# A split of 319 and 247 tokens, one tile that makes keys only, and three tiles with half their queries' scores, in an eight-core transformer kernel

**Profile.** One profiled execution on the slowest core, in us unless ns is written; L12 is line 12 of the kernel. 1 busy time (PEld: TensorE's weight loads), 2 busy tenths in 40 slices (PEclk: granted clock), 3 DMA queues, 4 the chain that ended last, 5 costly groups with the idle time before them and its releaser, 6 DMA issues.

```text
span 519.8 us, 11609 instructions; the slowest of 8 cores (515.0 to 519.8 us)
## 1 busy us (share of the span) xinstructions
PE 461.0 (89%) x3886; PEld 317.8 (61%) x3886; DVE 394.7 (76%) x968; ACT 401.1 (77%) x787; POOL 251.2 (48%) x229
## 2 busy tenths in 40 slices
PE   3899989647799999999999999999999999999974
PEld 2464335314466767767667667677667676776753
DVE  4747784385788898798898798788889889879632
ACT  1435563224589899999999999999999989999874
POOL 2000000034765665666576576576576566566500
PEclk9988899876899999999999999999999999999996
DMA  6555000000000000600000600042001500000000
GB/s 164 176 202 204 1 1 1 0 0 0 1 5 9 2 2 2 195 17 5 2 1 2 206 9 2 3 160 54 4 0 60 147 1 3 1 2 2 1 1 15
DMA packets 21285, 21.60 MB, mean 42 GB/s; under 512 B 7278, under 2 KB 19180, under 8 KB 20332
## 3 DMA queue, kind: packets, MB, share of 16 engines
q1 hardware_dynamic: 20796, 20.41, 12.8%
q10 hardware_dynamic: 432, 0.46, 0.3%
HBM read 20.67 MB, written 0.20 MB: 40 GB/s over the span
## 4 chain that ended last, share of the span: by engine, by line
PE 49%; DVE 32%; issue 14%; ACT 2%; DMA 1%; POOL 1%; DVEq 1%; SPq 0%; ACTq 0%; POOLq 0%
PE ps L344 10%; PE ps L598 6%; PE ps L421 5%; PE ps L469 5%; PE ps L525 5%; PE ps L550 5%; DVE small L1067 5%; DVE small L1127 4%; PE ps L618 3%; DVE arena L1042 2%; PE ps L432 2%; PE ps L450 2%; DVE small L1120 2%; DVE arena L1053 2%; DVE small L1060 2%
## 5 line engine op out<-in xcount | busy, mean ns | idle before, releaser
L344 PE MATMUL ps<-ident,arena 128*128 128x128 f32 x588 | 99.9, 291 | 37.1 <-DVE arena L1155 14.2
L344 PEld LDWEIGHTS ps<-ident,arena 128*128 128x128 f32 x588 | 68.6, 145 | 72.3 <-DVE arena L1155 22.3
L469 PE MATMUL ps<-wqkvb,arena 128*128 128x512 f32 x160 | 82.2, 617 | 5.3 <-issue 3.4
L1275 POOL TENSOR_TENSOR arena<-arena,small 128x512 f32<-128x512 f32 x40 | 41.8, 1045 | 82.2 <-DVE small L1120 82.2
L1268 POOL TENSOR_TENSOR arena<-arena,small 128x512 f32<-128x512 f32 x40 | 51.1, 1296 | 41.6 <-DVE small L1085 41.6
L1247 POOL TENSOR_TENSOR arena<-tabb,scl 128x256 f32<-128x256 f32 x20 | 14.8, 738 | 97.6 <-PE ps L344 97.6
L1255 POOL TENSOR_TENSOR arena<-arena 128x512 f32<-128x512 f32 x40 | 50.4, 1276 | 12.5 <-DVE arena L1043 12.5
L525 PEld LDWEIGHTS ps<-KT,QTz 128*64 128x64 f32 x1280 | 42.1, 142 | 19.7 <-ACT QTz L777 16.1
L1261 POOL TENSOR_TENSOR arena<-arena 128x512 f32<-128x512 f32 x40 | 50.8, 1270 | 4.4 <-DVE arena L1053 4.4
L550 PE MATMUL ps<-arena 64*128 64x256 f32 x320 | 47.7, 420 | 3.5 <-ACT arena L790 3.2
L777 ACT ACTIVATE QTz<-ps 64x512 f32<-64x512 f32 x80 | 47.3, 591 | 4.5 <-PE ps L344 3.6
(11 more groups left out here) (129 smaller groups left out, 927.6 us busy)
## 6 DMA issues: line engine op xcount, KB each, us to landing
wqkvb<-in_L_ffn_Wqkv SPq DMA_DIRECT2D x6, 1536.0 KB, 9.4
wob<-in_L_ffn_Wo SPq DMA_DIRECT2D x6, 512.0 KB, 9.1
w1b<-in_L_ffn_W SPq DMA_DIRECT2D x6, 341.0 KB, 3.1
arena<-const_own_mask SPq DMA_DIRECT2D x1, 1216.0 KB, 9.1
arena<-in_L_attn_x SPq DMA_DIRECT2D x4, 256.0 KB, 7.8
w2b<-in_L_ffn_W SPq DMA_DIRECT2D x12, 64.0 KB
tabb<-const_rotary SPq DMA_DIRECT2D x1, 512.0 KB, 8.9
arena<-in_L_wmod ACTq DMA_DIRECT2D x1, 384.0 KB, 6.9
```

What stands on the lines that cost most here:

```text
L344: return nc.tensor.transpose(o, i, ident[0:n, 0:n])
L469: return mm(o, xs[e % 2][:, W:], wqkvb[:, w:w + 512], start=True, stop=True)
```

**Starting point.**

| what | value |
|---|---|
| time, median of 3 runs | 521.26 us (520.54 to 521.81) |
| the profiled execution's own time | 521.69 us |
| its span, slowest core (core 0) | 519.8 us |
| spans of the eight cores | 515.0 to 519.8 us |
| TensorE matmul busy | 461.0 us, 89% |
| ScalarE busy | 401.1 us, 77% |
| VectorE busy | 394.7 us, 76% |
| GpSimd busy | 251.2 us, 48% |
| chain that ended last | TensorE 49%, VectorE 32%, issue 14% |
| mean granted clock of TensorE, die 0 and die 1 | 0.956 and 0.962 |

**Computes.**

```python
def shift_tokens(t):
    a, s = jnp.split(t, 2, -1)
    s = jnp.pad(s, ((0, 0), (1, 0), (0, 0)))[:, :-1]
    return jnp.concatenate([a, s], -1)
...
def attn_layer(x, Wqkv, qs, ksc, Wo):
    qkv = x @ Wqkv
    q, k, v = jnp.split(qkv, 3, -1)
    q = l2norm(sh(q)) * qs
    k = l2norm(sh(k)) * ksc
    q = q * cos * scale + rotate_half(q) * sin * scale
    k = k * cos * inv + rotate_half(k) * sin * inv
    return local_attention(q, k, v) @ Wo   # each window sees itself and the one before
...
for i in range(DEPTH):          # 6
    x = attn_layer(shift_tokens(x), Wqkv[i], q_scale[i], k_scale[i], Wo[i]) + x
    x = ffn_layer(shift_tokens(x), ln_g[i], ln_b[i], W1[i], b1[i], W2[i], b2[i]) + x
```

**Change tried.**

`FIRST_CORE` goes from 305 to 319, so the other cores own 247 tokens instead of 249. The number of tiles stays 20. Three lists are made from the number of queries that a layer still has to give: `KEYS_ONLY` holds tile 4 (the first of layer 1), `UPPER_HALF` holds tiles 4, 11, 14 and 17 (the first of layers 1, 3, 4 and 5). For tile 4 only what makes keys is left: input, key projection, squares and norms, rotation, transposes, storing. For tiles 11, 14 and 17 the score matmuls, the storing of transposed queries, the mask addition, maximum, subtraction, exponential, sum, reciprocal and product are done for the upper block of 64 queries alone; the projections, the transposes, the values, the output and the feed-forward stay whole. The same operations on all other tiles are written with one more dimension. Semaphore counts leave out tile 4 where it has no such work. Two memsets are added at the start of GpSimd.

```diff
-FIRST_CORE = 305
+FIRST_CORE = 319
...
+QUERIES = [max(FIRST_CORE, OTHERS + 1 + LOOK_BACK * (L - 1 - l)) for l, t in TILES]
+KEYS_ONLY = [e for e in range(E) if QUERIES[e] <= P * (OT - 1 - TILES[e][1])]
+UPPER_HALF = [e for e in range(2, E) if QUERIES[e] <= P * (OT - TILES[e][1]) - P // 2]
...
+        of_keys = ("a_xs t_pk0 t_pk1 a_sqk0 a_sqk1 v_kk0 v_kk1 v_ssk0 v_ssk1 v_nx a_lnq a_rsq v_rs g_kr0 g_kr1 v_kn0 v_kn1 "
+                   "t_trk0 t_trk1 a_kcar0 a_kcar1 a_KT0 a_KT1 g_tab").split()
             if e >= 0:
-                eng.wait_ge(S[name], min(e, E - 1) + 1)
+                eng.wait_ge(S[name], sum(1 for i in range(min(e, E - 1) + 1) if name in of_keys or i not in KEYS_ONLY))
...
+        def asked(e):
+            return live(e) and e not in KEYS_ONLY
+        def blocks(e):
+            return slice(1, 2) if e in UPPER_HALF else slice(0, 2)
+        def by_block(ap, e):
+            return ap.rearrange("p (a w k) -> p a w k", a=PR // 2, w=2)[:, :, blocks(e), :]
+        def per_block(ap, e):
+            return ap.rearrange("p (a w) -> p a w", w=2)[:, :, blocks(e)]
+        def spread(ap, e):
+            return per_block(ap, e)[:, :, :, None].broadcast_to([P, PR // 2, 2 - blocks(e).start, NK])
...
             def queries(e, h):
-                if live(e):
+                if asked(e):
...
                     for p in range(PR // 2):
-                        for w in range(4):
+                        for w in range(2 * blocks(e).start, 4):
...
                     for r in range(2):
-                        last = A(Qz[DH * r:DH * r + DH, :, :, r, :], q4[DH * r:DH * r + DH], ACT.Copy)
+                        w = 2 * blocks(e).start
+                        last = A(Qz[DH * r:DH * r + DH, :, w:, r, :], q4[DH * r:DH * r + DH, :, w:], ACT.Copy)
...
-                    A(half_of(pr, e, h), half_of(sm, e, h), ACT.Exp).then_inc(S["a_ex%d" % h], 1)
+                    A(by_block(half_of(pr, e, h), e), by_block(half_of(sm, e, h), e), ACT.Exp).then_inc(S["a_ex%d" % h], 1)
...
-                    V.tensor_reduce(smax[:, 8 * h:8 * h + 8], groups(half_of(sm, e, h)), AX.X, ALU.max)\
+                    V.tensor_reduce(per_block(smax[:, 8 * h:8 * h + 8], e), by_block(half_of(sm, e, h), e), AX.X, ALU.max)\
...
-                    s_ = groups(half_of(sm, e, h))
-                    G.tensor_tensor(s_, s_, smax[:, 8 * h:8 * h + 8][:, :, None].broadcast_to([P, H // 2, NK]),
-                                    ALU.subtract).then_inc(S["g_sub%d" % h], 1)
+                    s_ = by_block(half_of(sm, e, h), e)
+                    G.tensor_tensor(s_, s_, spread(smax[:, 8 * h:8 * h + 8], e), ALU.subtract).then_inc(S["g_sub%d" % h], 1)
...
+            G.memset(smax, 0.0)
+            G.memset(nq_x, 1.0)
```

More of the change, by code:

```diff
@@ L854, in _ @@
                 ffn_normed(n - 3)
-                if live(n - 3):
+                if asked(n - 3):
                     nc.scalar.preload_act_table_set(GELU_SET)
@@ L1110, in masked_scores @@
                     o = tile(e) * 2 * NK
[L1111 to L1114, removed]
+                    n = 2 - blocks(e).start
+                    V.tensor_tensor(by_block(half_of(sm, e, h), e), by_block(sc[h], e),
+                                    maskb[:, o:o + 2 * NK].rearrange("p (w k) -> p w k", w=2)[:, None, blocks(e), :]
+                                    .broadcast_to([P, PR // 2, n, NK]), ALU.add).then_inc(S["v_ms%d" % h], 1)
             def score_maxima(e, h):
-                if live(e):
+                if asked(e):
                     need(dve, "v_ms%d" % h, e)
                     need(dve, "g_sub%d" % h, e - 1)
-                    V.tensor_reduce(smax[:, 8 * h:8 * h + 8], groups(half_of(sm, e, h)), AX.X, ALU.max)\
+                    V.tensor_reduce(per_block(smax[:, 8 * h:8 * h + 8], e), by_block(half_of(sm, e, h), e), AX.X, ALU.max)\
                         .then_inc(S["v_mx%d" % h], 1)
             def inverse_sums(e, h):
-                if live(e):
+                if asked(e):
                     need(dve, "a_ex%d" % h, e)
                     need(dve, "g_pn%d" % h, e - 1)
-                    link(V.tensor_reduce(rsum[:, 8 * h:8 * h + 8], groups(half_of(pr, e, h)), AX.X, ALU.add))
-                    V.reciprocal(rinv[:, 8 * h:8 * h + 8], rsum[:, 8 * h:8 * h + 8]).then_inc(S["v_ri%d" % h], 1)
+                    r_ = per_block(rsum[:, 8 * h:8 * h + 8], e)
+                    link(V.tensor_reduce(r_, by_block(half_of(pr, e, h), e), AX.X, ALU.add))
+                    V.reciprocal(per_block(rinv[:, 8 * h:8 * h + 8], e), r_).then_inc(S["v_ri%d" % h], 1)
             def attention_residual(e):
-                if live(e):
+                if asked(e):
                     need(dve, "t_out0", e)
@@ L1185, in result @@
             def result(e):
-                if live(e) and layer(e) == L - 1:
+                if asked(e) and layer(e) == L - 1:
                     need(dve, "v_xa", e)
@@ L1271, in scores_below_max @@
             def scores_below_max(e, h):
-                if live(e):
+                if asked(e):
                     need(pool, "v_mx%d" % h, e)
-                    s_ = groups(half_of(sm, e, h))
-                    G.tensor_tensor(s_, s_, smax[:, 8 * h:8 * h + 8][:, :, None].broadcast_to([P, H // 2, NK]),
-                                    ALU.subtract).then_inc(S["g_sub%d" % h], 1)
+                    s_ = by_block(half_of(sm, e, h), e)
+                    G.tensor_tensor(s_, s_, spread(smax[:, 8 * h:8 * h + 8], e), ALU.subtract).then_inc(S["g_sub%d" % h], 1)
             def probabilities(e, h):
-                if live(e):
+                if asked(e):
                     need(pool, "v_ri%d" % h, e)
-                    p_ = groups(half_of(pr, e, h))
-                    G.tensor_tensor(p_, p_, rinv[:, 8 * h:8 * h + 8][:, :, None].broadcast_to([P, H // 2, NK]),
-                                    ALU.mult).then_inc(S["g_pn%d" % h], 1)
+                    p_ = by_block(half_of(pr, e, h), e)
+                    G.tensor_tensor(p_, p_, spread(rinv[:, 8 * h:8 * h + 8], e), ALU.mult).then_inc(S["g_pn%d" % h], 1)
             pool.wait_ge(t_x2T, 1)
```

**Effect.** The kernel now needs 0.88% less time.

| | before | after |
|---|---|---|
| median, 10 runs each on one chip | 521.98 us (520.54 to 522.39) | 517.11 us (516.47 to 518.86) |
| ratio | | 0.9912, 95% interval 0.9900 to 0.9924 |
| span of the slowest core | 519.8 us (core 0) | 515.5 us (core 4) |

The kernel became faster by 4.9 us, about a third of the 13.8 us that were forecast, and the time lies outside the range. In some executions one die or both show a lower granted clock and the time is several per cent longer; the medians and ratios of the experiments leave these out, and experiments 5 and 6, where nearly all were of this kind (528.9 and 528.7 us, beside 531.7 us for the kernel before), are read from passes on cores at full clock.

A forecast was written before the change was run, and what follows sets the result against it. The prediction took TensorE to set the pace, VectorE close behind. It summed 10 us from tile 4 and 4.2 from the half tiles to 14.2, less a few tenths: 13.8 us gained, 507.4 us, range 503.5 to 512.0.

The forecast's parts named there:

- TensorE sets the pace: From about 140 us to the end, TensorE, busy 18.1 us of each 19.1 us step, sets the pace, VectorE close behind.
- TensorE loses 14.8 us of matmuls: Tile 4 keeps 2.0 us of key projection and 1.3 us of transposes, so TensorE loses about 14.8 us over three steps.
- With tile 4's work gone, VectorE and ScalarE hold three passes at 16.5, 14 and 14.5 us instead of 19.1, so 10 us are won.: Three steps around tile 4: the other engines' busy times bound them, and 10 us of the possible 12 are credited.
- Three upper-half tiles give 1.4 us each, because the wait for the layer norm shrinks too.: Tiles 11, 14, 17: half the score matmuls, four reductions and two mask additions go, L1155 wait shrinks; 4.2 us in all.
- Less regular access patterns and the split cost a few tenths.: Full tiles: less regular access patterns take a few tenths off the 14.2 us gain; the split itself moves little.
- The strongest way to a slower kernel: the clock falls.: Three thinned steps: idle TensorE's clock falls to 0.6, 39.6 us of matmuls take 66, kernel ends near 526 us; slower 0.02.

The follow-up runs named there:

- experiments 5 and 6: Changed kernel with, in 5, TensorE alone keeping all tile 4's work: 528.9 us; in 6, matmuls given back, tile 3's normalisation earlier, ScalarE's roots later: 528.7 us.

**Why the prediction was wrong.**

The direction was right. The size was wrong by a factor of nearly three: 13.8 us forecast, 4.9 us measured (ratio 0.9912, 0.9900 to 0.9924). Tile 4 is the tile that makes keys only, a pass is one step of the software pipeline (one per tile), and passes 3 to 6 hold all of tile 4's work.

**Main cause.** Taking tile 4's 14.8 us of matmuls away did not shorten the chains through the other engines that those matmuls had been hiding. Over the four passes that hold tile 4's work, core 0 went from 75.6 to 73.1 us; TensorE was busy 72.24 us before and 60.90 after, and idle 3.4 us before and 12.2 after. So of about 14.8 us of matmuls, 2.5 us became shorter passes, 8.8 us new idle time, and the rest, about 3.5 us, was taken up by the remaining matmuls at a lower clock. One of these chains shows it by itself: from the last output matmuls to the transpose that waits for the layer norm it takes 5.96 us before and 5.94 after, and TensorE's wait at its end went from 0.60 to 2.51 us. With 1.5 us of the missing matmuls given back to TensorE in that wait, on old data, the pass took 16.3 us as without them.

**Second cause: the clock.** After the gaps TensorE's granted clock fell to 0.5, which is 1.2 of 2.4 GHz, for two stretches of 3.4 us on seven cores and of 6.8 us on core 4, the slowest, whose four passes took 74.6 us. With 4.9 us of matmuls given back in the gaps the kernel had a ratio of 0.9885 (0.9859 to 0.9911) to the kernel before on the same chip, and the four passes took 71.0 us on the cores whose clock stayed up, against 73.1 with two stretches of 3.4 us: the clock cost 2.1 us there. The same stream of instructions took 17.9 us in pass 5 on the cores at full clock and 19.4 us on those with one low stretch. The Trainium skill, TensorE: Matmul & The Clock Gate, Part 1, has a block that sets this clock by how busy TensorE has been, and the Terms of that page put the penalty at the throttled time times (1 - K/N), which for 3.4 us at half clock is an estimate of 1.7 us. The trace agrees for this stretch with 1.5 us; for the two of the changed kernel the same working gives 3.4 us, and 2.1 us were measured.

Point by point:

- *TensorE sets the pace.* Right for the kernel before. With all of tile 4's work left on TensorE and taken from the other engines, the four passes took 74.7 us, 0.9 less than before, at full clock. In the changed kernel it is the waits between the engines that set passes 4 and 5.
- *TensorE loses 14.8 us of matmuls.* Right: with 4.9 us of them given back and the clock at full, it was busy 62.3 us, so 57.4 without them and 14.8 less than the 72.2 of the kernel before. In the changed kernel itself busy time fell by 11.3 us.
- *With tile 4's work gone, VectorE and ScalarE hold three passes at 16.5, 14 and 14.5 us instead of 19.1, so 10 us are won.* This is the step that failed. I bounded each pass by what each engine still had to do. The passes took 18.6, 16.3 and 19.4 us, and 18.8 for the fourth, in which VectorE was busy 13.1, 11.9, 15.0 and 15.2 us and ScalarE 16.2, 12.8, 14.0 and 14.5. None was full. What set them was the order in which the engines wait for each other and the lower clock, and 10 us became 2.5. Even at full clock, with the 4.9 us of matmuls given back, they came to 4.6 (75.6 to 71.0 us). Alone, the keys-only tile gave a ratio of 0.9980 (0.9966 to 0.9994).
- *Three upper-half tiles give 1.4 us each, because the wait for the layer norm shrinks too.* Mis-sized. Alone they gave a ratio of 0.9961 (0.9946 to 0.9977), and the traces show 2.1 us for the three, 0.7 each. TensorE's busy time fell by 0.9 and 1.1 us in the two tiles whose clock was 1.00 and 0.99 before (1.15 had been forecast), but the wait for the layer norm did not shrink: it is 0.62 us in the half tiles and was 0.6 us in the same passes before. The wait ahead of the values went from 0.15 to 0.31 us. A reduction over half of the columns also took 0.42 us and not 0.34. The Trainium skill, VectorE: DVE Perf Modes, section on the TRN2 errata, states a fixed cost per instruction on VectorE. The trace agrees: the 0.68 and 0.42 us for 512 and 256 columns leave about 0.15 us that does not depend on the columns.
- *Less regular access patterns and the split cost a few tenths.* They cost nothing that can be seen: with the half tiles alone, the untouched passes kept their lengths to 0.1 us.
- *The strongest way to a slower kernel: the clock falls.* The mechanism was there, with two stretches of 3.4 us at 0.5 and 2.1 us of loss (6.8 us each on the slowest core), and not three whole passes at 0.6. It belonged into the sum of the likeliest case and not only among the ways to be slower.

**What stays open.** The reported time is that of the slowest core, and low stretches differ from core to core: with the keys-only tile alone two cores had them twice as long and took 74.7 us for the four passes instead of 73.1. Why the cores differ was not tried. On the chip of the experiments the two parts measured alone come to 1.0 and 2.0 us, where the whole change gave 4.9 us on the other chip; as the changed kernel was not run beside them, it stays open whether the chip or the slowest core makes the difference. Nor does any run tell how much of the 10 us could be had with another order of the loops. With tile 3 normalised earlier and ScalarE's roots for tile 5 taken later, a wait of 1.0 us went and one of 1.5 us came for it.

**What to carry to other kernels.**

In a software pipeline in which TensorE is busy 95% of each pass, ScalarE 93% and VectorE 86%, work taken out of one pass is not worth its busy time. Follow each chain that leaves the busy engine and comes back to it, and subtract from its length the work that is left to fill it: here 5.9 us from the output matmuls to the layer norm, of which 1.9 us more went unfilled. Then look what the new gaps do to TensorE's clock, and if they lower it, matmuls put into them that nobody needs can pay for themselves.

**What the runs showed of the hardware.**

- TensorE's granted clock fell to 0.5 although no wait around it was longer than 2.5 us (changed kernel), and in the kernel with matmuls given back even where none was longer than 1.05 us. There it fell on five cores and not on three, with the same instructions.
- At half clock six feed-forward matmuls took 1.48 us instead of 0.93, and 16 value matmuls 3.68 us instead of 2.00 (counted as the trace lists them).
- A third level was granted too: on core 4 of the changed kernel the clock was about 0.81 for 15 us, and pass 7, which holds most of it, took 20.7 us instead of 19.2. The Trainium skill, TensorE: Matmul & The Clock Gate, Part 1, describes a peak-current limiter that takes a whole die to 13/16 once three of its cores run dense matmuls, and holds it there while the load lasts. The level in the trace agrees, the rest does not: core 5 had the same 15 us and cores 2 and 3 stretches of about 4 us, but cores 0, 1, 6 and 7, with the same instructions, had none from 170 to 480 us.

```profile
248.80:269.50 20.70, 19.54 (x183) 14.59 (x183) 16.38 (x39) 17.97 (x36) 12.36 (x11) 0.90 0.01 2
253.00:255.00 2.00, 2.00 (x18) 1.61 (x18) 1.35 (x5) 1.68 (x3) 0.13 (x1) 0.81 0.04 8
```
